# Edge value rows and two bias rows split in one 66-row tile, each bias one product of two rows

## The diff under test

The six `Ev` rows and two copies of each of the two biases are laid out by the host in one array of 66 rows (biases at rows 32 and 33, and 64 and 65; the rest zeros). One load on the SyncE queue, ahead of the value weights, brings it in; before, two small loads on the ScalarE queue did. ScalarE writes the tile rounded and times a 0/1 mask of rows, in one activation between the weighted rows of chunks 3 and 4, and VectorE subtracts it from the tile: masked rows are left with the low part, the others with the rounded high part. Each bias enters as one product with two rows on both sides. GpSimd builds the mask from columns of the identity in three operations instead of one, earlier in its list.

```diff
--- before.py
+++ after.py
@@ -26,6 +26,8 @@
 DSTL = 16
 GATES = 3
 EV_ROWS = 6
+ROW_OF_BIAS = (32, 64)
+SPLIT_ROWS = 66
 MIXC = (2 * BASES + 1) * DSTL
 ONES_RING = 4
 NORM_RING = 6
@@ -44,7 +46,7 @@
 NORM, W1, EK, EQ, IDXB, IDXM, S2, COMP, SMALLS = 0, 16, 32, 36, 40, 41, 42, 43, 51
 
 
-def gnn_stack(nc: bass.Bass, x_d, ints_d, smalls_d, biases_d, ev_d, wkq_d, wv_d, conv_d, u_d, vt_d, w3_d, out_d):
+def gnn_stack(nc: bass.Bass, x_d, ints_d, smalls_d, biases_d, rows_d, wkq_d, wv_d, conv_d, u_d, vt_d, w3_d, out_d):
     with ExitStack() as ctx:
         def sb(name, shape, dt=F32):
             return ctx.enter_context(nc.sbuf_tensor(name, shape, dt))
@@ -108,12 +110,11 @@
         h1_hl = at("h1_hl", [P, 2, D], F32R, KEYS)
         u_w = sb("u_w", [P, DC, RANK])
         vt_w = sb("vt_w", [RANK, D])
-        bias_r = at("bias_r", [1, 3, D], F32, ROWS)
-        bias_hl = [at("bias0_hl", [1, 2, D], F32R, TILE * 10), at("bias1_hl", [1, 2, D], F32R, ONES)]
+        bias_r = at("bias_r", [1, D], F32, ROWS)
         bias3 = sb("bias3", [P, D])
-        ev = at("ev", [EV_ROWS, D], F32, ROWS + 6144)
-        ev_hl = at("ev_hl", [EV_ROWS, D], F32R, ROWS + 6144)
-        ev_hi = at("ev_hi", [EV_ROWS, D], F32R, TILE * 11)
+        rows = at("rows", [SPLIT_ROWS, D], F32, ROWS + 6144)
+        rows_hl = at("rows_hl", [SPLIT_ROWS, D], F32R, ROWS + 6144)
+        rows_hi = at("rows_hi", [SPLIT_ROWS, D], F32R, TILE * 11)
 
         ints = sb("ints", [P, 3, EC], I32)
         parts = sb("parts", [P, 2, EC], I32)
@@ -122,9 +123,9 @@
         ident = sb("ident", [P, P])
         fold = sb("fold", [P, P])
         zeros = sb("zeros", [P, HALF], BF16)
-        ones_r = sb("ones_r", [1, P], F32R)
-        ones = sb("ones", [1, P])
-        low_row = sb("low_row", [EV_ROWS, 1])
+        ones_r = sb("ones_r", [SPLIT_ROWS, P], F32R)
+        ones = sb("ones", [SPLIT_ROWS, P])
+        low_row = sb("low_row", [SPLIT_ROWS, 1])
         mix_w = sb("mix_w", [P, MIXC])
         gate_w = sb("gate_w", [GATES * DSTM, GATES * DSTM])
         norm_hl = sb("norm_hl", [P, 2, EC])
@@ -185,12 +186,12 @@
         ssq = sb("ssq", [P, 2])
         table = sb("table", [P, 3])
 
-        names = """ld_ints ld_smalls ld_x ld_wv ld_ev ld_u ld_vt ld_rows ld_bias3 stored
+        names = """ld_ints ld_smalls ld_x ld_wv ld_split ld_u ld_vt ld_rows ld_bias3 stored
             iota_ready ident_ready eq_ready mix_w_ready gate_w_ready warm_ready eps_ready
             var0 std0 rstd0 cen0_ready cen0_turned h_t_ready norm_ready gate_z gate_e dstm_rows gate_hi_rows gate_lo_rows
             pair_rows type_rows type_n_rows type_n_rows_v t_half t_used t0_taken t1_taken g_done g_taken s_done s_taken
             kq_done kq_taken kq_turned kq_t_ready qk_done v_done v_hi v_lo
-            att_max prob_ready mass_ready mass_hi mass_rows p_turned p_t_hi p_t_lo mass_t_ready rows_hi rows_lo ev_hi ev_masked ev_split low_row_ready m_done x1_ready half1 var1 std1 rstd1 nmr_ready
+            att_max prob_ready mass_ready mass_hi mass_rows p_turned p_t_hi p_t_lo mass_t_ready rows_masked rows_split low_row_ready m_done x1_ready half1 var1 std1 rstd1 nmr_ready
             h1_ready h1_hi h1_lo h1_turned h1_t_ready mix_done adj_hi adj_lo norm_cols_ready  adj_t_ready
             w0_hi w0_lo loop0_used bases0_used agg0_done g0_hi g0_lo conv0_done
             h2_hi h2_lo h2_ready h2_turned h2t_hi h2t_lo w1_hi w1_lo agg1_done g1_hi g1_lo conv1_done
@@ -224,12 +225,13 @@
             sp.dma_start(smalls[:], smalls_d).then_inc(S["ld_smalls"], 16)
             for c in range(DC):
                 sp.dma_start(wkq[:, c, :], wkq_d[c * P:(c + 1) * P, :]).then_inc(ld_wkq[c], 16)
+            sp.dma_start(rows[:], rows_d).then_inc(S["ld_split"], 16)
             sp.dma_start(wv[:], chunks(wv_d)).then_inc(S["ld_wv"], 16)
             for k in range(BASES + 1):
                 sp.dma_start(w0[k][:], chunks(conv_d[k])).then_inc(ld_conv[k], 16)
             sp.dma_start(u_w[:], chunks(u_d)).then_inc(S["ld_u"], 16)
             sp.dma_start(vt_w[:], vt_d).then_inc(S["ld_vt"], 16)
-            sp.dma_start(bias3[:], biases_d[3:4, :].broadcast_to([P, D])).then_inc(S["ld_bias3"], 16)
+            sp.dma_start(bias3[:], biases_d[1:2, :].broadcast_to([P, D])).then_inc(S["ld_bias3"], 16)
             sp.wait_ge(S["kq_done"], 1)
             sp.dma_start(w1[0][:], chunks(conv_d[5])).then_inc(ld_conv[5], 16)
             sp.wait_ge(S["v_done"], 1)
@@ -281,11 +283,15 @@
                                             pattern=[[-1, DSTM]], channel_multiplier=1))
             link(pool.memset(ones[:], 1.0))
             pool.tensor_copy(ones_r[:], ones[:]).then_inc(S["gate_w_ready"], 1)
+            low_of = (4, 5, ROW_OF_BIAS[0] + 1, ROW_OF_BIAS[1] + 1)
+            link(pool.tensor_tensor(low_row[:], ident[0:SPLIT_ROWS, low_of[0]:low_of[0] + 1],
+                                    ident[0:SPLIT_ROWS, low_of[1]:low_of[1] + 1], ALU.add))
+            link(pool.tensor_tensor(low_row[:], low_row[:], ident[0:SPLIT_ROWS, low_of[2]:low_of[2] + 1], ALU.add))
+            pool.tensor_tensor(low_row[:], low_row[:], ident[0:SPLIT_ROWS, low_of[3]:low_of[3] + 1], ALU.add).then_inc(S["low_row_ready"], 1)
             pool.tensor_tensor(mix_w[:, 0:2 * BASES * DSTL].rearrange("p (b m) -> p b m", m=DSTL),
                                same_m.broadcast_to([P, 2 * BASES, DSTL]), comp.broadcast_to([P, 2 * BASES, DSTL]),
                                ALU.mult).then_inc(S["mix_w_ready"], 1)
             pool.tensor_copy(mix_w[:, 2 * BASES * DSTL:MIXC], fold[:, 96:112]).then_inc(S["mix_w_ready"], 1)
-            pool.tensor_tensor(low_row[:], ident[0:EV_ROWS, 4:5], ident[0:EV_ROWS, 5:6], ALU.add).then_inc(S["low_row_ready"], 1)
             for i in range(2):
                 h = slice(i * HALF, (i + 1) * HALF)
                 pool.wait_ge(S["h2_lo"], i + 1)
@@ -316,8 +322,7 @@
 
             act.wait_ge(S["eps_ready"], 1)
             act.activation(table[:, 0:1], eps[:], ACT.Sqrt).then_inc(S["table_ready"], 1)
-            act.dma_start(bias_r[:], biases_d[0:3, :].rearrange("(o a) n -> o a n", o=1)).then_inc(S["ld_rows"], 16)
-            act.dma_start(ev[:], ev_d).then_inc(S["ld_ev"], 16)
+            act.dma_start(bias_r[:], biases_d[0:1, :]).then_inc(S["ld_rows"], 16)
             act.wait_ge(S["var0"], 1)
             act.activation(std[:, 0:1], stats[:, 7:8], ACT.Sqrt, bias=eps[:]).then_inc(S["std0"], 1)
             for i in range(2):
@@ -337,11 +342,10 @@
             act.copy(k_te[:, :, 0:P], ps_x[:, 0:2 * P].rearrange("p (c n) -> p c n", c=2)).then_inc(S["kq_t_ready"], 1)
             act.copy(flat(q_t[:]), ps_x[:, 2 * P:D]).then_inc(S["kq_t_ready"], 1)
             weighted(3)
+            act.wait_ge(S["ld_split"], 16)
+            act.wait_ge(S["low_row_ready"], 1)
+            act.activation(rows_hi[:], rows[:], ACT.Copy, scale=low_row[:]).then_inc(S["rows_masked"], 1)
             weighted(4)
-            act.wait_ge(S["ld_ev"], 16)
-            act.copy(ev_hi[:], ev[:]).then_inc(S["ev_hi"], 1)
-            act.wait_ge(S["ld_rows"], 16)
-            act.copy(bias_hl[0][:, 0, :], bias_r[:, 0, :]).then_inc(S["rows_hi"], 1)
             act.wait_ge(S["g_done"], 1)
             act.copy(gates_sb[0:GATES * DSTM, :], ps_g[0:GATES * DSTM, :]).then_inc(S["g_taken"], 1)
             high0(1, 0)
@@ -372,7 +376,6 @@
             for i in range(2):
                 h = slice(i * HALF, (i + 1) * HALF)
                 act.activation(h1_hl[:, 0, h], x1[:, h], ACT.Relu, bias=nmr[:], scale=rstd[:, 1:2]).then_inc(S["h1_hi"], 1)
-            act.copy(bias_hl[1][:, 0, :], bias_r[:, 1, :]).then_inc(S["rows_hi"], 1)
             act.wait_ge(S["deg_ready"], 1)
             act.activation(deg[:, 1:2], deg[:, 0:1], ACT.Sqrt).then_inc(S["deg_std"], 1)
             high0(3, 0)
@@ -538,16 +541,8 @@
                 pair_rows(c)
             for c in range(4, ACT_CHUNKS):
                 type_rows(c)
-            def rows_low(k):
-                dve.wait_ge(S["rows_hi"], k + 1)
-                dve.tensor_tensor(bias_hl[k][:, 1, :], bias_r[:, k, :], bias_hl[k][:, 0, :].bitcast(F32), ALU.subtract).then_inc(S["rows_lo"], 1)
-
-            dve.wait_ge(S["ev_hi"], 1)
-            dve.wait_ge(S["low_row_ready"], 1)
-            dve.tensor_scalar(ev_hi[:], ev_hi[:].bitcast(F32), low_row[:], None, ALU.mult).then_inc(S["ev_masked"], 1)
-            rows_low(0)
-            dve.wait_ge(S["ev_masked"], 1)
-            dve.tensor_tensor(ev_hl[:], ev[:], ev_hi[:].bitcast(F32), ALU.subtract).then_inc(S["ev_split"], 1)
+            dve.wait_ge(S["rows_masked"], 1)
+            dve.tensor_tensor(rows_hl[:], rows[:], rows_hi[:].bitcast(F32), ALU.subtract).then_inc(S["rows_split"], 1)
 
             cnt, opened, shut = sums[:, 0, :], sums[:, 1, :], sums[:, 2, :]
             dve.wait_ge(S["s_taken"], 1)
@@ -600,7 +595,6 @@
             dve.reciprocal(deg[:, 2:3], deg[:, 1:2]).then_inc(S["deg_inv"], 1)
             dve.wait_ge(S["deg_inv"], 1)
```

(25 more changed lines are left out.)

## The computation

```python
# block 0: attention over 128 nodes, 2048 edges
s = sigmoid((edge_attr - idx_bias) * idx_mult)
w = concatenate([s, 1.0 - s], axis=-1)
rv = w @ Ev                                      # Ev: (2, 512)
M = A @ v
M = M + segment_sum(A[src, dst][:, None] * rv, src, num_segments=n)
# block 1: twice, with (basis0, bias0, loop0, relu) and (basis1, bias1, loop1, no relu)
m = sum over b of comp[etypes][:, b, None] * (h @ basis[b])[src]
agg = segment_sum(m * norm[:, None], dst, num_segments=n)
out = agg + bias + h @ loop_w
```

## Baseline

| | before |
|---|---|
| median of 3 runs | 93.2 us |
| profiled execution, its own time | 93.34 us |
| span of the profile | 91.5 us |
| TensorE matmul, busy | 87.0 us (95%) |
| TensorE weight load, busy | 63.9 us (70%) |
| VectorE, busy | 63.8 us (70%) |
| ScalarE, busy | 50.2 us (55%) |
| GpSimd, busy | 8.1 us (9%) |
| chain that ended last | TensorE 73%, VectorE 17%, DMA 3%, ScalarE 3% |
| granted TensorE clock | 1.0 (full) |

### Profiler output for the unedited kernel

One profiled execution on the slowest core, in us unless ns is written; L12 is line 12 of the kernel. 1 busy time (PEld: TensorE's weight loads), 2 busy tenths in 40 slices (PEclk: granted clock), 3 DMA queues, 4 the chain that ended last, 5 costly groups with the idle time before them and its releaser, 6 DMA issues.

```text
span 91.5 us, 1192 instructions
## 1 busy us (share of the span) xinstructions
PE 87.0 (95%) x393; PEld 63.9 (70%) x393; DVE 63.8 (70%) x155; ACT 50.2 (55%) x101; POOL 8.1 (9%) x27
## 2 busy tenths in 40 slices
PE   5999999989999999999999999999999999999970
PEld 3684588755386888766788878588888876667830
DVE  0499999965956899976599999449998007245040
ACT  6049780398979599926399481279900005316200
POOL 6378300000000000000000000140000000000000
PEclk9999999999999999999999999999999999999999
DMA  2898999999999700000291069991000000000003
GB/s 29 242 336 277 404 396 387 387 387 388 272 335 380 267 26 0 0 0 0 43 366 56 0 190 399 377 358 51 0 0 0 7 0 0 0 0 0 0 0 115
DMA packets 8403, 14.82 MB, mean 162 GB/s; under 512 B 1159, under 2 KB 1415, under 8 KB 8398
## 3 DMA queue, kind: packets, MB, share of 16 engines
q1 hardware_dynamic: 8384, 14.73, 47.1%
q10 hardware_dynamic: 14, 0.02, 0.1%
HBM read 14.49 MB, written 0.26 MB: 161 GB/s over the span
## 4 chain that ended last, share of the span: by engine, by line
PE 73%; DVE 17%; DMA 3%; ACT 3%; issue 1%; DVEq 0%
PE ps_t L704 12%; DVE pair_oh L458 7%; PE ps_b L760 4%; PE ps_o L798 4%; DMA r<-in_x 3%; PE ps_s L913 2%; PE ps_o L857 2%; PE ps_s L682 2%; PE ps_o L856 2%; PE ps_a L844 2%; PE ps_o L858 2%; PE ps_a L845 2%; PE ps_a L857 2%; PE ps_a L856 2%; PE ps_o L849 2%; PE ps_o L845 2%
## 5 line engine op out<-in xcount | busy, mean ns | idle before, releaser
L475 DVE TENSOR_TENSOR w_lo<-w,w_hi 128x1024 fp32r<-128x1024 f32 x18 | 20.8, 1214 | 0.0
L309 ACT CAST w_hi<-w 128x1024 fp32r<-128x1024 f32 x18 | 17.9, 1064 | 0.0
L704 PE MATMUL ps_t<-pair_oh,type_n 128*128 128x512 f32 x64 | 16.5, 403 | 0.0
L704 PEld LDWEIGHTS ps_t<-pair_oh,type_n 128*128 128x128 f32 x64 | 11.7, 188 | 3.1 <-issue 0.6
L303 ACT ACTIVATE type_n<-type_oh,norm_hl 128x256 fp32r<-128x256 f32 x16 | 7.1, 499 | 4.2 <-DVE type_oh L463 4.2
L458 DVE TENSOR_SCALAR pair_oh<-iota,keys 128x512 fp32r<-128x512 f32 x16 | 6.8, 487 | 0.0
L682 PE MATMUL ps_o<-zeros 128*128 128x256 bf16 x23 | 5.3, 417 | 1.1 <-DVE zeros L486 1.1
L431 ACT ACTIVATE r<-r,neg_mean 128x256 f32<-128x256 f32 x1 | 0.5, 508 | 10.1 <-DVE neg_mean L647 10.1
L292 POOL TENSOR_TENSOR r<-h_hl 128x256 f32<-128x256 f32 x2 | 1.4, 738 | 49.0 <-DVE h_hl L629 49.0
L469 DVE TENSOR_SCALAR type_n<-iota,keys,norm_hl 128x256 fp32r<-128x256 f32 x16 | 5.5, 409 | 0.0
L682 PEld LDWEIGHTS ps_o<-zeros 128*128 128x128 bf16 x23 | 3.2, 144 | 2.4 <-DVE zeros L486 1.1
(11 more groups left out here) (280 smaller groups left out, 180.7 us busy)
## 6 DMA issues: line engine op xcount, KB each, us to landing
w<-in_conv SPq DMA_DIRECT2D x10, 1024.0 KB, 10.8
wkq<-in_wkq SPq DMA_DIRECT2D x4, 256.0 KB, 3.8
wv<-in_wv SPq DMA_DIRECT2D x1, 1024.0 KB, 7.7
w<-in_w SPq DMA_DIRECT2D x1, 1024.0 KB, 8.4
r<-in_x SPq DMA_DIRECT2D x1, 256.0 KB, 2.7
bias<-in_biases SPq DMA_DIRECT2D x1, 256.0 KB, 9.6
out<-h SPq DMA_DIRECT2D x2, 128.0 KB, 1.7
u_w<-in_u SPq DMA_DIRECT2D x1, 128.0 KB, 14.4
```

The lines of the kernel that those rows point to most:

```text
L309: act.copy(flat(w_hi[:, c, :]), flat(w[:, c, :])).then_inc(done, 1)
L475: dve.tensor_tensor(flat(w_lo[:, c, :]), flat(w[:, c, :]), flat(w_hi[:, c, :]).bitcast(F32), ALU.subtract).then_inc(done, 1)
L704: last = pe.matmul(ps_t[i][:], type_n[:, c % NORM_RING, j, i * P:(i + 1) * P], pair_oh[:, c, :], start=(c == 0 and j == 0), stop=(c == EC ...
```

## On the chip

New time over old: 0.9876, so faster.

The median fell from 93.28 to 92.18 us (four runs each; ratio 0.9876, 95% interval 0.9849 to 0.9903), that is by 1.1 us, or 1.2%. Timed a second time, the changed kernel took 92.17 us beside 93.21 us (0.9865, 0.9823 to 0.9907). Its single runs spread more than those of the kernel before: 91.69 to 92.52 us in 8 runs, against 92.88 to 93.53 us in 32. The ratios are not exactly those of the medians: a saving by the ratio differs by up to 0.2 us from one by the medians.

The account below looks back on a forecast made before the run. The prediction took TensorE to bound the kernel from about 20 us on. Gains of 0.35 (fold), 0.24 (first bias) and 0.2 us (second bias) summed to 0.8 us, giving 92.4 us, within 91.9 to 92.9 8 times in 10.

Parts of the forecast that it names:

- The first term, the fold: At TensorE's fold of the gate sums: ScalarE's bank copy starts at about 18.8 instead of 19.41 us, gaining about 0.35 us.
- cover, not path: On ScalarE ahead of the fold: of the 1 us it saves, all beyond about 0.35 us shortens nothing on the path.
- The second term, the first bias: At the first bias on TensorE: one product takes 0.42 us where two took 0.66, giving back 0.24 us.
- The third term, the second bias: At the second bias: TensorE goes on at about 58.3 instead of 58.5 us, after ScalarE's high half; 0.2 us gained.
- The forecast's way to a slower kernel: Row tile lands after 18 us, ScalarE stalls at the masked copy, fold shifts 0.6 us or more: about 93.6 us; slower 0.05.

## Review

### Why the prediction was right, and where its sum was not

The forecast was 92.4 us, 0.8 us less than before, within 91.9 to 92.9; the measured 92.18 us lies in it, and the mechanism named first was the right one: the fold waits for two small copies on ScalarE that the change takes out of its way.

**The main cause.** The fold is the group of products by which TensorE sums up the edge gates; it needs ScalarE's copy of the gate bank. In the kernel before, two small copies on ScalarE (0.51 and 0.53 us of its chain) stood between the weighted rows of chunk 4 and the copy of the gate bank, and TensorE's fold of the gate sums waited for that copy. Behind the fold TensorE runs almost without a break, so that what is won there stays won. With nothing but these two copies moved ahead of the weighted rows, into about 4 us in which ScalarE was idle, the old kernel took 92.25 us instead of 93.24 (ratio 0.9904, interval 0.9871 to 0.9937): 0.9 us by that ratio, against 1.2 us by the ratio for the whole change (1.0 against 1.1 us by the medians). With the one copy of the changed kernel put back in the old place, the fold waited for ScalarE again, and the median was 92.5 us; that fold started at 19.52 us, against 19.26 us in the trace of the old kernel with its copies moved, where TensorE began at the same time.

**The first term, the fold: forecast 0.35 us, too small.** Its step was to read from the one trace of before how long TensorE waited for the copy (0.35 us), to take that as all there was to gain, and to call the rest of what ScalarE saves "cover, not path". This holds, nearly, for executions in which TensorE comes as late as it did in that trace. In a second trace of the changed kernel its first product of keys and queries started at 6.80 us, as in the trace of before, and there the fold started at 19.57 instead of 20.03 us (0.46 us) and the execution's span was 90.7 instead of 91.5 us: 0.8 us, the forecast sum. That the sum is met there is in part luck: its terms 0.35, 0.24 and 0.2 us came out at 0.46, 0.24 and 0.05, one too small and one too large. (Part of the 0.46 is how the wait was read: the profile counts it from an end of the products ahead that it models, and in the second trace the fold starts at 19.57 us, before that modelled end, 18.66 + 1.07 = 19.73.) In the other trace of the same program that product started at 5.85 us and the fold at 18.63, 1.4 us earlier than before. The kernel before had little use for such executions: with its first product at 5.95 us, and four dummy products (on zeros, their results unused) put ahead of its gate products, its fold still started at 19.83 us and its median did not move (ratio 1.0006, interval 0.9988 to 1.0025). The same dummies cost the changed kernel 0.6 us by the medians (92.74 against 92.17), and 0.45 us of fold in the pair of traces that began alike (20.02 against 19.57). So the change took the fold off a chain over VectorE and ScalarE and put it on TensorE's own list where TensorE begins late. Where it begins early the gain is capped by that chain, now shorter by the copies: with its bias products doubled, which come behind the fold, the changed kernel began at 5.88 us, and its fold waited for the weighted rows and the bank copy until 18.94 us. That the median gains 1.1 us and not 0.8 fits a mixture of late and early starts; how often each comes was not counted. The 0.6 and the 0.45 us do not contradict each other: four runs of one kernel that spread over 0.8 us against nine of the other that spread over 0.9 us do not tell them apart.

**The second term, the first bias: forecast 0.24 us, measured 0.24.** One product with two rows took 0.42 us of the chain; two products took 0.65 or 0.66 us, with one row each as before or with two rows each. The load of the stationary operand (the one that TensorE holds while the other streams past) took 0.18 us with two rows, and 0.19 us with the 128 rows of the products with weights. The Trainium skill, in "TensorE: Matmul & The Clock Gate", section "LDWEIGHTS (loading the stationary operand)", says that such a load goes by columns and not by rows; these two loads, both of 128 columns, agree.

**The third term, the second bias: forecast 0.2 us, measured about 0.05.** Here TensorE's next work, the aggregate products, needs the high half of the hidden state, which ScalarE rounds. The step that failed was to let TensorE go on as soon as ScalarE's high half of the hidden state was written. The idea that this half and not the bias would bind was right. But the new chain has 0.14 us between the end of ScalarE's activation and the start of the aggregate product, and the next two products took 0.70 instead of 0.66 us. From the end of the last basis product to the third aggregate product it took 1.25 us, before 1.30, and with the product of the changed kernel doubled 1.32.

**The rest.** The forecast's way to a slower kernel was that the 132 KB load of rows lands after 18 us and holds up ScalarE. It did no harm: the masked copy ran at 12.61 us, straight after the weighted rows of chunk 3 and 4.6 us before those of chunk 4. The operations that VectorE and ScalarE lost near 34 to 36 us were not on the chain in either trace. The parts fit the whole: 0.9 us for the place of the copies, 0.24 and 0.05 us for the products, against 1.2 us for the whole change and 1.3 us the second time, all by the ratios; but the first of them is known only to 0.3 us either way. The traces say it more closely. From the start of the fold to the end, the three of the kernel before (as it was, with dummies, with its copies moved) and the one of the changed kernel with its bias products doubled took 73.26 to 73.37 us, the other four of the changed kernel 72.95 to 73.09. That is 0.28 us between the means, what the two bias products give; the load, the mask and the fewer operations on VectorE and ScalarE leave no other trace behind the fold.

### What to carry to other kernels

Small work on a helper engine costs what it delays, not what it takes: look where an engine sits idle just ahead of a bank copy on the path, and put side work there, ahead of the wait and not behind it. The gain is not only the wait that one trace shows; it is the distance to the next thing that binds (here 0.46 us in one execution and 1.40 us in another), and that may be something that varies from execution to execution, so read the spread of the runs and a second trace before a term is called exact. A product that is removed just ahead of a wait for another engine gives back little: 0.05 us here, against 0.24 us where TensorE had no such wait.

### What the runs showed of the hardware that was not expected

The start of TensorE's real work differs between executions of one program by almost 1 us. TensorE first runs dummy products on zeros. The same 20 of them (256 columns each) took 4.45 us in one execution of the changed kernel and 3.82 us in another, and the three behind them 0.64 and 0.33 us of the chain, 213 and 110 ns each (chain of the slow start, then of the other):

```profile
6.36 0.64 PE ps_o L676 x3
```

```profile
5.64 0.33 PE ps_o L676 x3
```

These two are the speeds of the lower and the higher level of the clock: 256 columns at 1.2 GHz are 213 ns, at 2.4 GHz 107 ns. In both executions the engine had done nothing but these dummies, from 1.06 us on, and four small transposes. In the first all 23 dummies ran slow (222 and 213 ns each), so the products turned fast at about 7 us; in the second the 20 average 191 ns, so the last of them, ahead of the transposes at 4.9 us, were fast already. The granted clock of the profile reads 1.00 for both starts, from 1 to 7 us, so the lengths of the products have to be read here. The Trainium skill, in "TensorE: Matmul & The Clock Gate", section "What's actually happening", says that the number of slow products varies from run to run of one kernel, and that the loss is under 1% of a typical span, so that one should not fit a model to the count. The traces agree with the first. As to the second, here the difference between two executions alone is 0.95 us at the first product of keys and queries, 1% of the 91 us span and nearly as much as the change itself brought.
